# Delta-rule stage: the next group's convolution, gates and short filter issued among this group's products; gram products per head on 32-row tiles

### Which function is being tuned?

```python
q = silu(causal_dw_conv(x @ Wq, conv_q_w))           # 4 taps; k and v_direct alike
beta = sigmoid(x @ Wb)
q = l2norm(q); k = l2norm(k); v = v_direct * beta; kb = k * beta
attn = -(kb @ k.T) * strict_low                       # per chunk
attn_inv = solve of the unit triangular system        # by rows
u = attn_inv @ v; w = attn_inv @ kb
# over the chunks, with the state S:
attn_loc = (q_i @ k_i.T) * incl_low
u_i = u_i - w_i @ S
o_i = q_i @ S + attn_loc @ u_i
S = S + k_i.T @ u_i
local_short = fir(v_direct, fir_short_w)              # 5 taps
local_long = fir(v_direct, fir_long_w)                # 64 taps
```

### What does the change do?

The convolution, the gates' products, silu, the normalising and the short filter become functions of a group. For group g+1 they are called within group g: one tap's product after each of the 16 half-levels of the solve, the silu after the expansion of the inverse, the turn of the values and the short filter between the rounds Z. For group 0 they are called in the last steps of layer 0. Normalised keys, values and k*beta have two buffers, one of them in space of layer 0. The gram products take the 32 rows of a head as both operands, without padded copies; their masks and the setup of the solve are done by halves. The mask and solve steps compute the same as before.

```diff
-        kT = sb("kT", [P, NT, 2 * P], life=first)
-        kz = sb("kz", [P, 2, NH, P], life=first)
+        between_parts = ups[:, T:5 * T]
+        qkn2 = [between_parts[:, 0:2 * T].rearrange("p (t h d) -> p t h d", t=NT, d=DV), sb("qkn", [P, NT, 2 * NH, DV], life=first)[:, :, :, :]]
+        vkb2 = [between_parts[:, 2 * T:4 * T].rearrange("p (t a h d) -> p t a h d", t=NT, a=2, d=DV), sb("vkb", [P, NT, 2, NH, DV], life=first)[:, :, :, :, :]]
+        uz = sb("uz", [P, NT, 2, NH, DV], life=first)
+        zb = W[:, AT["rope_c"][0]:AT["L0_ks"][1]].rearrange("p (t a h d) -> p t a h d", t=NT, a=2, d=DV)
+        lora = qkv[0:8, :, :].rearrange("p t c -> p (t c)")[:, 0:NLORA]
+        kq = sb("kq", [P, NT, 3 * P], life=first)
...
+        conv_bank = lambda t: (bkA[:, 0, :], bkA[:, 1, :], bkB[:, 1, 0, :], bkB[:, 1, 1, :])[t]
+        turn_to = lambda t: (bkA[:, 0, :], bkA[:, 1, :], bkC[:, :], bkD[:, :])[t]
+        gram_bank = lambda t, h: (bkA[:, 0, :], bkA[:, 1, :], bkC[:, :], bkD[:, :])[h] if t >= 2 else bkB[:, h // 2, h % 2, :]
+        short_bank = lambda g: bkD[:, :] if g else bkA[:, 0, :]
+        rows_of = lambda name, m: dw(name).rearrange("p (o c) -> p o c", o=1).to_broadcast([P, m, BLK])
+        quadrant = lambda n: slice(BLK * n, BLK * (n + 1))
...
+        def conv_pe(pe, g, n):
+            t, j = n // TAPS, n % TAPS
+            if n == 0:
+                if g:
+                    pe.wait_ge(*at("D.trA", Now(g - 1), 2))
+                    pe.wait_ge(*at("D.trD", Now(g - 1), 2))
+                    pe.wait_ge(*at("D.msk", Now(g - 1), 5))
+                else:
+                    pe.wait_ge(s_const, 7 + TAPS)
+                    pe.wait_ge(sem("A.nmT"), CORE["nmT"] * STEPS2)
+                    pe.wait_ge(sem("A.exp"), CORE["exp"] * STEPS2)
+                pe.wait_ge(*emptied("nT", G + g))
+            c = j + (t % 2) * P
+            mm = nc.tensor.matmul(conv_bank(t)[:, 0:3 * P], XT[:, g * GB + t // 2, c:c + P], conv_bc[:, j, :],
+                                  start=j == 0, stop=j == TAPS - 1, skip_group_check=True)
+            if n == NT * TAPS - 1:
+                mm.then_inc(sem("D.qkv"), 1)
+
...
+        def short_pe(pe, g, t):
+            if t == 0:
+                pe.wait_ge(*at("D.vTc", Now(g), 1))
+                pe.wait_ge(*at("D.ez", Now(g), 1))
+            for j in range(SHORT):
+                c = j + (t % 2) * P
+                mm = nc.tensor.matmul(short_bank(g)[:, t * P:(t + 1) * P], vTp[:, t // 2, c:c + P], dw("short")[:, j * P:(j + 1) * P],
+                                      start=j == 0, stop=j == SHORT - 1)
+            if t == NT - 1:
+                mm.then_inc(sem("D.sh"), 1)
+
+        def silu_act(act, g):
+            i = Now(g)
+            act.wait_ge(*at("D.z", i, 1))
+            nc.scalar.activation(ez, bkA[:, 0, 3 * P:3 * P + NT * NH], ACT.Exp, scale=-1.0).then_inc(sem("D.ez"), 1)
+            act.wait_ge(*at("D.qkv", i, 1))
+            if g:
+                act.wait_ge(sem("v_out"), 16 * g)
+                act.wait_ge(*at("D.vkb", Now(g - 1), 1))
+                act.wait_ge(*at("D.qkn", Now(g - 1), 1))
+            for n, bank in enumerate((bkA[:, :, :], bkB[:, 1, :, :])):
+                nc.scalar.activation(qkv[:, 2 * n:2 * n + 2, :], bank[:, :, 0:3 * P], ACT.Silu).then_inc(sem("D.silu"), 1)
+
...
+        def squares_pool(pool, g):
+            i = Now(g)
+            if g:
+                pool.wait_ge(*at("D.ss", Now(g - 1), 1))
+            pool.wait_ge(*at("D.silu", i, 2))
+            qk = qkv[:, :, 0:2 * P].rearrange("p t (h d) -> p t h d", d=DV)
+            nc.gpsimd.tensor_tensor(sq[:, :, :, :], qk, qk, ALU.mult).then_inc(sem("D.sq"), 1)
+            bb = beta.rearrange("p (t h o) -> p t h o", h=NH, o=1).to_broadcast([P, NT, NH, DV])
+            pool.wait_ge(*at("D.beta", i, 2))
+            nc.gpsimd.tensor_tensor(vkb2[g % 2][:, :, 0], qkv[:, :, 2 * P:3 * P].rearrange("p t (h d) -> p t h d", d=DV), bb, ALU.mult).then_inc(sem("D.vkb"), 1)
+            pool.wait_ge(*at("D.qkn", i, 1))
+            nc.gpsimd.tensor_tensor(vkb2[g % 2][:, :, 1], qkn2[g % 2][:, :, NH:2 * NH, :], bb, ALU.mult).then_inc(sem("D.vkb"), 1)
+
...
+        def delta_pe(pe, g, i):
+            if g:
+                pe.wait_ge(*at("D.oc", Now(g - 1), 2))
+                pe.wait_ge(*at("D.uz", Now(g - 1), 3))
+            else:
+                pe.wait_ge(sem("T.free"), LAST_OF_FIRST)
+            pe.wait_ge(*at("D.shc", i, 1))
             pe.wait_ge(*at("D.qkn", i, 1))
             pe.wait_ge(*at("D.vkb", i, 2))
+            qkn, vkb = qkn2[g % 2], vkb2[g % 2]
             for t in range(NT):
-                mm = nc.tensor.transpose(bkC[:, t * P:(t + 1) * P], qkn[:, t, NH:2 * NH, :].rearrange("q h d -> q (h d)"), ident)
-            mm.then_inc(sem("D.tr"), 1)
-            for t in range(NT):
-                if t >= 2:
-                    pe.wait_ge(*at("D.trc", i, t - 1))
-                for n, a in enumerate((kb[:, t, :, :], qkn[:, t, 0:NH, :])):
-                    mm = nc.tensor.transpose(bkA[:, t % 2, n * P:(n + 1) * P], a.rearrange("q h d -> q (h d)"), ident)
+                for n, a in enumerate((qkn[:, t, NH:2 * NH, :], vkb[:, t, 1, :, :], qkn[:, t, 0:NH, :])):
+                    mm = nc.tensor.transpose(turn_to(t)[:, n * P:(n + 1) * P], a.rearrange("q h d -> q (h d)"), ident)
                 mm.then_inc(sem("D.tr"), 1)
             for t in range(NT):
-                pe.wait_ge(*at("D.trc", i, t + 1))
-                pe.wait_ge(*at("D.kz", i, NH * (t + 1)))
-                if t >= 2:
-                    pe.wait_ge(*at("D.msk", i, t - 1))
+                pe.wait_ge(*at("D.trD" if t else "D.trA", i, 2 if t >= 2 else 1))
+                if t == 2:
+                    pe.wait_ge(*at("D.trA", i, 2))
                 for h in range(NH):
-                    mm = nc.tensor.matmul(bkB[:, t % 2, h // 2, h % 2 * 2 * P:(h % 2 + 1) * 2 * P], kz[:, t % 2, h, :], kT[:, t, :],
-                                          start=True, stop=True)
-                mm.then_inc(sem("D.gram"), 1)
+                    r = quadrant(h)
+                    nc.tensor.matmul(gram_bank(t, h)[:, t % 2 * 2 * P:(t % 2 + 1) * 2 * P], kq[r, t, 0:P], kq[r, t, P:3 * P],
+                                     start=True, stop=True, skip_group_check=True).then_inc(sem("D.gram"), 1)
 
             def block_products(bank, left, right, done):
 
                 for m in range(NT * NH // 2):
                     for n in range(NU):
-                        r = slice(BLK * n, BLK * (n + 1))
+                        r = quadrant(n)
                         mm = nc.tensor.matmul(bank[r, m, :], left[r, m, :], right[r, m, :], start=True, stop=True, skip_group_check=True)
                         if m == NT * NH // 2 - 1:
                             mm.then_inc(done, 1)
 
+            def between(n):
+                if g + 1 < G:
+                    conv_pe(pe, g + 1, n)
+
             for l in range(1, LEVELS):
-                pe.wait_ge(*at("D.cm", i, l))
                 for a in range(2):
-                    ready = at("D.tc", i, 2 * l + a + 1)
-                    pe.wait_ge(s_memset, 12)
-                    pe.wait_ge(*ready)
+                    if l == 1:
+                        pe.wait_ge(*at("D.msk", i, a + 3))
+                    pe.wait_ge(*at("D.cm", i, a + 1 if l == 1 else l + 1))
+                    pe.wait_ge(*at("D.tc", i, 3 * (a + 1) if l == 1 else 2 * l + a + 3))
                     block_products(X_bank(a), Cl[:, l - 1, half(a), :], Tc[:, half(a), :], sem("D.mmX"))
+                    between(4 * (l - 1) + a)
                 for a in range(2):
                     if l > 1:
                         pe.wait_ge(*at("D.tcT", i, 2 * (l - 2) + a + 1))
-                    ready = at("D.xs", i, 2 * (l - 1) + a + 1)
-                    pe.wait_ge(s_memset, 12)
-                    pe.wait_ge(*ready)
+                    pe.wait_ge(*at("D.xs", i, 2 * (l - 1) + a + 1))
                     block_products(Y_bank(a), TcT[:, half(a), :], Xs[:, half(a), :], sem("D.mmY"))
-
-            pe.wait_ge(*at("D.expA", i, 6))
-            pe.wait_ge(*at("D.expD", i, 6))
+                    between(4 * (l - 1) + a + 2)
+            if g + 1 < G:
+                betas_pe(pe, g + 1)
+
             pe.wait_ge(*at("D.lt", i, 1))
             for t in range(NT):
+                pe.wait_ge(*at("D.expA", i, 4 + 4 * (t // 2 + 1)))
+                pe.wait_ge(*at("D.expD", i, 4 + 4 * (t // 2 + 1)))
+                if t == 2 and g + 1 < G:
+                    pe.wait_ge(*at("D.silu", Now(g + 1), 2))
                 for h in range(NH):
                     mm = nc.tensor.matmul(bkB[:, t // 2, t % 2, h * P:(h + 1) * P], Tf[:, t * NH + h, :], LT[:, t * NH + h, :],
                                           start=True, stop=True)
...
                     mm.then_inc(sem("D.mmZ"), 1)
+                if g + 1 < G and n == 0:
+                    values_turn_pe(pe, g + 1)
```

(211 more changed lines are left out.)

281 lines of the change are left out of this document (87 added, 194 removed).

### What does the profiler show before the change?

How to read it: one execution, slowest core, us unless ns; L and a number is a source line. 1 busy time by engine, 2 the same in 40 slices (tenths; PEclk the granted TensorE clock), 3 DMA queues, 4 the chain that set the end, 5 groups by cost and what they waited for, 6 DMA issues and landing times. The chain is left out here.

```text
span 1493.2 us, 28452 instructions
## 1 busy us (share of the span) xinstructions
PE 1083.5 (73%) x12238; PEld 684.3 (46%) x12238; DVE 713.5 (48%) x1703; ACT 526.2 (35%) x786; POOL 169.5 (11%) x130
## 2 busy tenths in 40 slices
PE   4787777777375965966867465345687799999997
PEld 2455544443254855756657333123455543333332
DVE  2457667886843142152142226654467744334243
ACT  1355666656221021021211122322365553333332
POOL 1111111100212030030030111211011000000000
PEclk9999999998695885776877756556699989999999
DMA  5523232220030000000030310611132000000000
GB/s 153 106 65 65 59 68 60 60 44 2 7 120 4 8 15 4 7 15 3 22 51 2 103 32 29 139 44 22 32 67 65 2 1 0 1 7 7 0 8 7
DMA packets 42304, 56.30 MB, mean 38 GB/s; under 512 B 3386, under 2 KB 38971, under 8 KB 39363
## 3 DMA queue, kind: packets, MB, share of 16 engines
q1 hardware_dynamic: 42178, 54.48, 15.7%
HBM read 39.79 MB, written 14.68 MB: 36 GB/s over the span
## 5 line engine op out<-in xcount | busy, mean ns | idle before, releaser
L869 DVE TENSOR_REDUCE mx<-bkA 128x4 f32<-128x512 f32 (+1 forms) x192 | 200.5, 1044 | 125.4 <-PE bkA L798 89.0
L1029 ACT ACTIVATE wide<-bkB 128x1024 f32<-128x1024 f32 x192 | 163.0, 880 | 102.6 <-PE bkB L835 70.9
L2119 ACT ACTIVATE pair<-bkB,MW 128x512 f32<-128x512 f32 x128 | 86.8, 687 | 166.9 <-PE bkB L2005 139.1
L2075 DVE TENSOR_TENSOR pair<-pair,bkA 128x1024 f32<-128x1024 f32 x64 | 77.6, 1219 | 126.7 <-PE bkA L2013 126.7
L2005 PE MATMUL bkB<-XT,MW 128*128 128x512 f32 x256 | 126.8, 617 | 0.0
L2025 PE MATMUL bkC<-pair,MW 128*128 128x512 f32 x256 | 121.4, 597 | 5.9 <-DVE pair L2075 5.9
L2025 PEld LDWEIGHTS bkC<-pair,MW 128*128 128x128 f32 x256 | 46.5, 189 | 64.6 <-issue 44.0
L822 PE MATMUL bkB<-nmT,sel 64*128 64x256 bf16 (+1 forms) x768 | 73.1, 270 | 0.3 <-ACT nmT L1021 0.3
L2005 PEld LDWEIGHTS bkB<-XT,MW 128*128 128x128 f32 x256 | 43.2, 188 | 45.8 <-issue 45.8
L790 PE MATMUL bkA<-ops 48*128 48x256 bf16 (+1 forms) x384 | 38.2, 282 | 32.0 <-DVE mx L869 26.8
L702 PE MATMUL bkD<-W,wide 128*128 128x128 f32 x16 | 4.5, 434 | 74.1 <-DVE wide L1604 74.1
(11 more groups left out here) (328 smaller groups left out, 2025.0 us busy)
## 6 DMA issues: line engine op xcount, KB each, us to landing
stack_scratch<-ups SPq DMA_DIRECT2D x24, 384.0 KB, 2.5
ops<-stack_scratch SPq DMA_DIRECT2D x84, 64.0 KB
pair<-stack_scratch SPq DMA_DIRECT2D x84, 64.0 KB
ops<-in_taps SPq DMA_DIRECT2D x2, 2048.0 KB, 11.2
MW<-in_MW SPq DMA_DIRECT2D x4, 1024.0 KB, 17.3
ops<-stack_scratch SPq DMA_DIRECT2D x12, 192.0 KB
pair<-stack_scratch SPq DMA_DIRECT2D x12, 192.0 KB
W<-in_W SPq DMA_DIRECT2D x1, 2179.0 KB, 8.8
```

Source lines behind the costliest of these rows:

```text
L869: nc.vector.tensor_reduce(mx[:, b, qt, :, 2 * u:2 * u + 2], bkA[:, :, 0:2 * kw].rearrange("q a (h k) -> q a h k", h=2), AX.X, ALU.max).the ...
L1029: nc.scalar.activation(pT[:, n % 2, kt, :, 0:wd], bkB[:, kt, :, 0:wd], ACT.Exp, scale=SCALE).then_inc(sem("A.exp"), 1)
L2075: nc.vector.tensor_tensor(hT[:, n % 2, :, :], hr[:, n % 2, :, :], bkA[:, n % 2, :].rearrange("p (o t) -> p o t", o=1).to_broadcast([P, HID ...
L2119: nc.scalar.activation(hr[:, n % 2, f, :], bkB[:, n % 2, f, :], ACT.Relu, bias=mw("eb1")[:, 2 * (n % NE) + f:2 * (n % NE) + f + 1]).then_i ...
```

### What were the times without the change?

| | us |
|---|---|
| median of 3 runs | 1488.09 (1487.3 to 1505.68) |
| time of the profiled execution | 1495.01 |
| its span in the trace | 1493.2 |
| TensorE products busy | 1083.5 (73%) |
| TensorE weight loads busy | 684.3 (46%) |
| VectorE busy | 713.5 (48%) |
| ScalarE busy | 526.2 (35%) |
| GpSimd busy | 169.5 (11%) |
| mean granted TensorE clock, of full speed | 0.833 |

### What was predicted before the run?

The prediction took one dependent chain per group, 107.7 us each, as the bound, with no engine full. Savings of 109 + 15 less losses of 51 and 15 give 58 us: 1430 us, between 1402 and 1464.

### What happened to the run time?

The kernel now needs 4.7% less time.

The changed kernel takes 1426.49 us (median of 4 runs, 1411.51 to 1431.49) against 1491.28 us for the kernel before on the same chip: a ratio of 0.9532, with a 95% interval from 0.9432 to 0.9633. (The ratio is formed over the runs; the two medians alone give 0.9565.) That is 65 us less by the medians and 70 us by the ratio. In the profiled executions the span fell from 1493.2 to 1420.8 us.

The account below looks back on a forecast made before the run.

Parts of the forecast that it names:

- The head of a group leaves the chain: Start of each group: both head stretches go, 27.3 us for each of four groups, 109 us saved.
- The convolution goes into the holes of the solve: In the solve, three groups: 15.6 us of passes against 14.3 us of holes, 5 us lost per group.
- Feared most: Solve stays at half clock, passes of 0.992 us miss the holes: about 1510 us; chance of slower 0.03.
- The convolution's price: Convolution placed in the solve: 32 passes at 0.486 us, 15.6 us per group.
- Filter, turn and silu come back behind the solve: Behind the solve, three groups: short filter and turns cost 8 us, the next group's silu 4 us, per group.
- The gram part: Gram products before the solve: fall from 16.8 to about 13 us, masks stay; another 15 us saved.
- The first group's head, moved among the last steps of layer 0: Last attention steps, TensorE working 7.3 of 25 us: 15 us charged for queueing there.
- the 51 said: Work put back into three groups, 17 us each: 51 us lost in all.
- the 58 us forecast: Whole kernel: 109 + 15 - 51 - 15 us, a saving of 58 us.

### Why was the prediction right?

**The main cause.** Three of four groups lost their head. Before, each group began with convolution, silu, normalising and short filter, 27.5, 28.6 and 27.0 us for groups 1 to 3, in which nothing of the group before ran. Now a group begins with its gram part, and that work lies in the group before. With everything put back at the group's start and only the gram part changed, the kernel took 1467.81 us (0.9801 of before); with all of it moved, 0.9532. So the move is worth some 40 us, and the new gram part, with its setup by halves, 28 us; both together are the measured 65 to 70.

**The head of a group leaves the chain: right.** The forecast was 27.3 us for each group. For the last group, which has nothing to take in, the time fell from 98.4 us with the heads in place to 71.2 us, by 27.2 (70.3 to 76.0 in the other kernels with the head moved, so 22 to 28).

**The convolution goes into the holes of the solve: right, and the loss was smaller than said.** I took 5 us per group. In the changed kernel the solves with the convolution inside took 30.90, 27.40 and 27.50 us; with the convolution put behind the solve they took 27.0, 25.70 and 26.70. That is a loss of 1 to 4 us. The run that decides put 16 useless convolution products into the last group's solve: 10.6 us more of TensorE work, and the solve took 27.20 us against 27.70 without them. The short passes of the solve left holes of about 2 us after each 128, 13.2 us of waiting in group 1 before the change; with a longer product behind every 64 it is 1.9 us. The granted clock in the solve is 0.9 instead of 0.5, and 64 short passes take 0.68 us instead of 0.86. Feared most was that the half clock would stay and each pass take 0.992 us; it did so only for the first passes of a solve.

**The convolution's price was overstated.** I multiplied 32 passes by their duration of 0.486 us, 15.6 us. Put in one lump behind the solve they took 11.8 us, and in group 2 the stretch grew by 6.7 us only, since TensorE had waits there that they covered. The kernel with that lump took 1443.73 us, 0.9647 of before. Hence most of the gain of the move would have come without the place inside the solve, which is worth an estimated 15 to 18 us.

**Filter, turn and silu come back behind the solve: right in kind, 12 us said.** The stretch from the solve to the last round Z took 24.1, 32.5 and 24.6 us in groups 0 to 2, and 18.5 to 19.3 with nothing moved: 5 to 6 us in two of them. TensorE's wait for the silu in it was 2.7 us in group 1 (4 were said). In group 1 the granted clock over the stretch was 0.68 instead of 0.93, and the same 32 passes took 6.93 us instead of 3.68:

```profile
560.09 2.55 PE L502 MATMUL bkB<-pair 128*128 128x128 f32 x16 [2.74 <-ACT qkv L379]
562.43 6.93 PE L515 MATMUL bkA<-vkb,pair 128*128 128x64 f32 x32
...
587.28 3.68 PE L515 MATMUL bkA<-W,pair 128*128 128x64 f32 x32
```

It is no property of that group: in the kernel with useless products in the last solve the same dip came in group 2, and in the kernel with the first group's head put back in none.

**The gram part: the term that was mis-sized, 15 us said, 28 measured.** I counted only the stretch up to the solve; start to solve fell by 4.6 us per group, near the 4 forecast. The setup by halves, which was in the diff, I left out: a block of products starts while the second half is masked, and the expansion is split as well; solve and what follows lost another 3.4 us per group.

**The first group's head, moved among the last steps of layer 0: 12 us said, 1 us in the trace, and open by the times.** Layer 0 ends 17.8 us later than before (15 were allowed). The steps' own instructions queue behind the moved work, and not on TensorE alone. VectorE stands for the gates and for the squares on GpSimd before it goes on with a step:

```profile
404.19 0.17 DVE L409 TENSOR_SCALAR o_tm<-o_tm 128x16 f32<-128x16 f32 x1 [5.39 <-ACT o_tm L372]
...
408.98 1.22 DVE L415 TENSOR_REDUCE o_tm<-sq 128x32 f32<-128x1024 f32 x1 [4.33 <-POOL sq L397]
```

With that head alone put back, the first group ended at 511.8 us, and with it moved at 510.9. That kernel took 1433.05 us, 0.9599 of before (0.9558 to 0.9641): 10 us from the change by the ratios, but within its interval. Whether the first head gained anything is not shown.

**The sum.** Added up over the traces, with 27.2 us for each of the four heads, the groups that took work in gave back an estimated 14, 22 and 11 us, 47 against the 51 said, and layer 0 ended 15.0 us later than with nothing moved, as said. That makes 47 us for the move where the sum had 43, and the times give 40. So the 58 us forecast lie 7 us from the 65 measured (12 by the ratio) mainly because of the gram part. That the 51 came out so near is partly luck: single terms were too high, and the dip in group 1's clock, some 8 us, which the prediction did not have, made up for it. The 107.7 us that the prediction gives to each group before is group 1's; the others took 102.4 to 104.5, and no term of the sum hangs on it.

### What carries over to other kernels?

When a stage repeats a chain group by group, look for the stretch in which the busiest engine waits for "issue" between many short instructions: a few long instructions of the next group cost little there (1 to 4 us here for a convolution that takes 11.8 us by itself), while the same work at the group's start is paid in full. Give back into the sum what the moved work does to the queues of all engines at its new place; where the new place has its own chain, as in the last steps of layer 0 here, little may be left of the gain. And price a run of passes by the distance from first start to last end, not by the sum of the durations.

### What was not expected of the hardware?

The holes come with the instruction stream. In the last solve of the changed kernel there is one after each 128 passes with their 128 weight loads. Over the same stretch (695 to 724 us) the queue for instructions moved what the first line says; the second is the traffic in 40 slices, and the third the same for the solve of group 1 (526 to 554 us):

```profile
q8 instruction: 7, 0.11, 1.7%
GB/s 0 0 23 0 0 0 0 23 0 0 0 0 0 23 0 0 0 0 23 0 0 0 0 23 0 0 0 0 23 0 0 0 0 23 0 0 0 0 0 0
GB/s 0 0 0 0 0 23 0 0 0 0 23 0 0 0 0 23 0 0 0 23 0 0 0 0 23 0 0 0 0 23 0 0 0 0 23 0 0 0 0 0
```

Seven packets, 0.11 MB, hence about 16 KB each; in the solve of group 1, which has the convolution inside and only 1.9 us of such waits, it moved seven as well. Each of the seven holes of the last solve ends 2.3 to 2.6 us after a packet starts. The Trainium skill ("Runtime: NRT & Kernel Launch", section "Instruction fetch mechanics") says that an engine's instructions are refilled in blocks of 16 KiB, 256 instructions, and that the cost of crossing a boundary is mostly hidden. The count agrees with this trace. Hidden it is not here: with 128 short passes in about 2 us it showed as 1.5 to 2.3 us each time. The packets start 3.5 to 3.9 us apart in the last solve and 3.3 to 3.5 us apart in group 1's, and the two solves last nearly alike (27.40 and 27.70 us) although TensorE works 25.26 us in one and 14.98 in the other. An estimate from these numbers: at one packet for 128 passes, as the holes have it, 990 passes take 7.7 packets, at 3.4 us each 26 us of the 27.40; the length of this solve then goes by the number of its instructions, and a convolution product adds few. That the refill is the cause is inferred from the count and the packets; no run took the refill away.

The clock follows the work. In the solve of 32x32 products TensorE was granted 0.50 in every kernel without the convolution inside (the lower level, 1.2 GHz), and 0.90 to 0.92 with it. The Trainium skill ("TensorE: Matmul & The Clock Gate", section "What's actually happening") has it that the throttled state is the default and activity lifts it; the trace agrees, and adding 16 products of no use raised the clock for the stretch behind the solve too, from 0.85 to 1.00.

The gain from 32-row tiles is plain in the gram part. With it alone changed, TensorE's busy time there fell from 8.69 to 4.52 us in group 1: the products of different heads, on 32 rows each, start within 0.02 us of each other (538.27, 538.28 and 538.29 us) and last 0.37 us. VectorE's fell from 13.17 to 10.32 us; the 16 copies into padded tiles, 4.6 us of it before, are gone.
